# A four-layer graph network written out without loops, with two VectorE operands moved to PSUM

## The edit

`chunks()` becomes a plain Python loop over the 49 chunks, so that all stages are written out: no hardware loop, no registers, no branches; `settle`, `gate` and `turns` go. The program that the compiler gets has 36003 instructions after and 12303 before, 13522 and 4450 of them on VectorE.

The index copies go with the waits on them. The indirect DMAs at L807, L813, L1579 and L2159 take their index columns straight from the tables `SRC`, `IDX2`, `GDST`, `ENDN` and `ENDO`, with a fixed column.

In the relations stage `TYR` becomes bf16. SyncE loads one row of 512 types (1 KB) instead of 256 KB in all partitions; TensorE spreads it over the partitions by a matmul with a row of ones into PSUM bank 4 (`spread_types`, after the chunk's eight message matmuls, for the next chunk), and L1856 reads the types from there. VectorE waits for this with the new semaphore `ty`; TensorE waits for the loaded row and for VectorE's last pick of the chunk before.

In the last stage beta is copied once into PSUM bank 4, and L2120 reads it from there.

```diff
 def chunks(eng, body, peel=1):
-        for k in range(peel):
-            for j in range(U):
-                body(k, j)
-        with eng.Fori(peel, NCH // U - 1) as k:
-            for j in range(U):
-                body(k, j)
-        for j in range(U):
-            body(NCH // U - 1, j)
-        body(NCH // U, 0)
+        for c in range(NCH):
+            body(c // U, c % U)
...
-                    pool.tensor_copy(IC[b][:, 0:4], index[:, bass.ds(c * G, G)]).then_inc(ic, 1)
-                    if l == 0:
-                        pool.tensor_copy(IC[b][:, 4:8], GDST[:, bass.ds(c * G, G)]).then_inc(ic, 1)
-                    pool.wait_ge(ic, (c + 1) * (2 if l == 0 else 1))
-                    settle(pool, turns["pool"])
                     for g in range(G):
                         pool.indirect_dma_start(
                             out=SR[b][:, g, :], out_offset=None, in_=source,
-                            in_offset=bass.IndirectOffsetOnAxis(ap=IC[b][:, g:g + 1], axis=0),
+                            in_offset=bass.IndirectOffsetOnAxis(ap=index[:, c * G + g:c * G + g + 1], axis=0),
...
-        TY = [take(CH) for _ in range(2)]
+        TYS = [take(CH // 2, 1).bitcast(BF16) for _ in range(2)]
+        TY = BK[4]
...
-                    sp.dma_start(TY[b], TYR[0:1, cols].broadcast_to([P, CH])).then_inc(row_ld[b], 16)
+                    sp.dma_start(TYS[b], TYR[0:1, cols]).then_inc(row_ld[b], 16)
...
+                def spread_types(n, k):
+                    b, q = half(n, k)
+                    c = k * 4 + n
+                    te.wait_ge(row_ld[b], q * 32 + 32)
+                    at_least(te, pk, c * ND)
+                    te.matmul(TY[:, :], ones3[0:1, :], TYS[b], start=True, stop=True).then_inc(ty, 1)
...
+                    if c != NCH - 1:
+                        spread_types(j + 1, k)
                     if known(j, k) != 0:
                         turn(j - 1, k)
...
+                    dve.wait_ge(ty, c + 1)
                     for r in BY_DVE:
...
-                        dve.scalar_tensor_tensor(PICK[r % 3], TY[b], float(r), RS[b], ALU.is_equal, ALU.mult).then_inc(pk, 1)
+                        dve.scalar_tensor_tensor(PICK[r % 3], TY[:, :], float(r), RS[b], ALU.is_equal, ALU.mult).then_inc(pk, 1)
...
+        BE = BK[4][:, 0:F]
...
-                    dve.tensor_tensor(NEW[b], NEW[b], be3b[:, :].unsqueeze(1).broadcast_to([P, G, F]), ALU.add).then_inc(nb, 1)
+                    dve.tensor_tensor(NEW[b], NEW[b], BE.unsqueeze(1).broadcast_to([P, G, F]), ALU.add).then_inc(nb, 1)
...
+                dve.tensor_copy(BE, be3b[:, :]).then_inc(bp, 1)
+                dve.wait_ge(bp, 1)
                 chunks(dve, body)
```

More of the change, by code:

```diff
@@ L58, in at_least @@
     eng.wait_ge(sem, value)
-def settle(eng, turns):
-    eng.sem_inc(turns, 1)
 def program(nc, x, src, dst, eattr, etype, W0, as0, ad0, b0, W1n, W1e, a1, W2, b2, g2, be2,
@@ L80, in program @@
     CNR = dram("CNR", (1, EP))
-    TYR = dram("TYR", (1, EP))
+    TYR = dram("TYR", (1, EP), BF16)
     MKB = dram("MKB", (R, EP), BF16)
@@ L104, in end_phase @@
         nc.all_engine_barrier()
-    turns = {name: lasting(f"turns_{name}") for name in ("pool", "sync", "vector", "tensor")}
     HT = sb("HT", [P, EP], F32)
@@ L149, in program @@
     IDX2 = sb("IDX2", [P, NT], I32)
-    IC = [sb(f"IC{i}", [P, 8], I32) for i in range(2)]
     IT = sb("IT", [P, 8], F32)
@@ L239, in _ @@
             sp.wait_ge(v, 1)
-            for row, tile in ((CUB, cUb), (CUR, cU), (CNR, cN), (TYR, fTy)):
+            for row, tile in ((CUB, cUb), (CUR, cU), (CNR, cN), (TYR, fTyb)):
                 sp.dma_start(row.rearrange("a (q j) -> (a q) j", j=256), tile).then_inc(st0, 16)
@@ L293, in _ @@
             link(dve.tensor_copy(cUb, cU))
+            link(dve.tensor_copy(fTyb, fTy))
             dve.wait_ge(wloads, total_loads - 16 * 11)
@@ L407, in chunks @@
     def chunks(eng, body, peel=1):
-        for k in range(peel):
-            for j in range(U):
-                body(k, j)
-        with eng.Fori(peel, NCH // U - 1) as k:
-            for j in range(U):
-                body(k, j)
-        for j in range(U):
-            body(NCH // U - 1, j)
-        body(NCH // U, 0)
+        for c in range(NCH):
+            body(c // U, c % U)
     def sync_wait(sp, sem, value):
         at_least(sp, sem, value)
-        if not isinstance(value, int):
-            settle(sp, turns["sync"])
-    def gate(eng, name, count):
-        if not isinstance(count, int):
-            settle(eng, turns[name])
     def half(n, k):
@@ L1406, in phase_c @@
             ("weights_loaded", "mask_loaded", "rows_loaded", "rows_stored", "rows_scattered"))
-        (hp, ms, ag, zm, ze, zr, el, tp, nw, ic, fl) = (sem(f"c{l}_{n}") for n in
+        (hp, ms, ag, zm, ze, zr, el, tp, nw, fl) = (sem(f"c{l}_{n}") for n in
             ("projected", "messages", "summed", "below_zero", "exp", "above_zero", "elu", "turned", "rows_new",
-             "index_columns", "slot_column"))
+             "slot_column"))
         with nc.Block() as block:
@@ L1573, in body @@
                         at_least(pool, sc[b], q * 64)
-                        pool.tensor_copy(IC[b][:, 0:4], ENDN[:, bass.ds(c * G, G)]).then_inc(ic, 1)
-                        pool.wait_ge(ic, c + 1)
                         pool.wait_ge(nw, c + 1)
-                        settle(pool, turns["pool"])
                         for g in range(G):
                             pool.indirect_dma_start(
-                                out=T2[:, :], out_offset=bass.IndirectOffsetOnAxis(ap=IC[b][:, g:g + 1], axis=0),
+                                out=T2[:, :], out_offset=bass.IndirectOffsetOnAxis(ap=ENDN[:, c * G + g:c * G + g + 1], axis=0),
                                 in_=NEW[b][:, g, :], in_offset=None, bounds_check=EP + N - 1, oob_is_err=False).then_inc(sc[b], 16)
@@ L1733, in body @@
                     c = k * 4 + j
+                    if c == 0:
+                        spread_types(0, 0)
                     at_least(te, ag, c - 1)
@@ L1954, in phase_last @@
         sq, nb = sem("l_squares"), sem("l_plus_beta")
-        (hd, xh, sm, gs, gd, mp, sp_, so, ag, qq, sd, rz, o, nw, ic) = (sem(f"l_{n}") for n in
+        bp = sem("l_beta_in_psum")
+        BE = BK[4][:, 0:F]
+        (hd, xh, sm, gs, gd, mp, sp_, so, ag, qq, sd, rz, o, nw) = (sem(f"l_{n}") for n in
             ("h_dst", "x_plus_h", "both_summed", "s_weighted", "d_weighted", "messages", "self_message", "self_evacuated", "summed",
-             "centred", "std", "rstd", "scaled", "rows_new", "index_columns"))
+             "centred", "std", "rstd", "scaled", "rows_new"))
         QL = [Q[:, 2 * i:2 * i + 2, :].rearrange("p a (b f) -> p (a b) f", b=2) for i in range(2)]
@@ L2153, in scatter @@
                     at_least(pool, sc[b], q * 64)
-                    pool.tensor_copy(IC[b][:, 0:4], ENDO[:, bass.ds(c * G, G)]).then_inc(ic, 1)
-                    pool.wait_ge(ic, c + 1)
                     pool.wait_ge(nw, c + 1)
-                    settle(pool, turns["pool"])
                     for g in range(G):
                         pool.indirect_dma_start(
-                            out=out, out_offset=bass.IndirectOffsetOnAxis(ap=IC[b][:, g:g + 1], axis=0),
+                            out=out, out_offset=bass.IndirectOffsetOnAxis(ap=ENDO[:, c * G + g:c * G + g + 1], axis=0),
                             in_=NEW[b][:, g, :], in_offset=None, bounds_check=N - 1, oob_is_err=False).then_inc(sc[b], 16)
```

12 lines of the change are left out of this document (5 added, 7 removed).

## What the kernel has to compute

```python
h = jnp.maximum(_layernorm(x), 0.0); x = x + gat(h, edges)             # layer 0: attention, 4 heads, ELU
h = jnp.maximum(_layernorm(x), 0.0); x = x + gat_e(h, edges, eattr)    # layer 1: attention with edge features
h = jnp.maximum(_layernorm(x), 0.0); x = x + relations(h, edges, type) # layer 2
h = jnp.maximum(_layernorm(x), 0.0); x = x + gat3(h, edges)            # layer 3: attention, self loops

# layer 2: each edge's message is W[type] @ h[src] + b[type]; sum by end node
H = jnp.einsum('nd,rhd->nrh', entity_emb, W)
out = zeros.at[dst].add(H[src, edge_type] + b[edge_type])
x = out + entity_emb                         # then layernorm, * gamma + beta
# layer 3, at its end
ln = ln_gamma * (out - mu) * jax.lax.rsqrt(var + LN_EPS) + ln_beta
return jax.nn.relu(ln) + x
```

## Baseline

| | |
|---|---|
| median of 3 runs | 4532.09 us (4531.82 to 4541.57) |
| profiled execution, its span | 4530.8 us, 62655 instructions |
| PE / PEld busy | 3005.7 / 1416.4 us (66 / 31%) |
| DVE busy | 3421.9 us (76%) |
| ACT busy | 2284.2 us (50%) |
| POOL busy | 2775.9 us (61%) |
| bytes moved by DMA | 752.23 MB, 166 GB/s |

### Profiler output for the unedited kernel

One profiled execution on the slowest core, in us unless ns is written; L12 is line 12 of the kernel. 1 busy time (PEld: TensorE's weight loads), 2 busy tenths in 40 slices (PEclk: granted clock), 3 DMA queues, 4 the chain that ended last, 5 costly groups with the idle time before them and its releaser, 6 DMA issues. The chain is left out here.

```text
span 4530.8 us, 62655 instructions
## 1 busy us (share of the span) xinstructions
PE 3005.7 (66%) x8663; PEld 1416.4 (31%) x8663; DVE 3421.9 (76%) x11837; ACT 2284.2 (50%) x6945; POOL 2775.9 (61%) x2661
## 2 busy tenths in 40 slices
PE   2555542444988855677677767777777688378886
PEld 1222211111433323344344433333333333133343
DVE  3333336554899979999888979999999522489997
ACT  0222211112777746888788856666666554223332
...
GB/s 95 258 256 258 259 190 122 178 172 122 129 126 125 127 103 142 180 180 181 150 140 138 140 117 145 140 146 143 142 147 140 87 141 141 81 268 281 274 280 196
DMA packets 749215, 752.23 MB, mean 166 GB/s; under 512 B 98800, under 2 KB 531296, under 8 KB 749074
## 3 DMA queue, kind: packets, MB, share of 16 engines
...
HBM read 499.57 MB, written 254.16 MB: 166 GB/s over the span
## 5 line engine op out<-in xcount | busy, mean ns | idle before, releaser
L807 POOL DMA_INDIRECT ARENA<-T,IC x588 | 602.3, 1024 | 260.7 <-issue 141.0
L736 PE MATMUL Q<-WW,U3T 128*128 128x256 f32 x1568 | 512.9, 484 | 0.0
L633 POOL TENSOR_TENSOR X<-X,be2b 128x512 f32<-128x512 f32 x196 | 253.5, 1293 | 262.3 <-ACT UU L703 175.0
L736 PEld LDWEIGHTS Q<-WW,U3T 128*128 128x128 f32 x1568 | 356.7, 239 | 164.9 <-issue 107.9
L1740 PE MATMUL BK<-ARENA,W2T 128*128 128x512 f32 x392 | 284.8, 843 | 171.9 <-DVE ARENA L1856 171.9
L670 ACT ACTIVATE U<-X,SMnm,SMr 128x128 f32<-128x128 f32 x784 | 320.9, 481 | 68.3 <-DVE SMnm L557 68.3
L935 DVE BATCH_NORM_STATS2 STS<-ARENA 128x128 f32 (+1 forms) x784 | 169.2, 277 | 202.4 <-DMA ARENA<-T,IC 202.4
L2159 POOL DMA_INDIRECT out_dram<-ARENA,IC x196 | 246.8, 1259 | 119.8 <-DVE ARENA L2123 68.5
L921 DVE TENSOR_TENSOR X<-X,c0b 128x512 f32<-128x512 f32 x196 | 136.4, 697 | 231.9 <-DMA X<-in_x_dram 230.1
L925 DVE BATCH_NORM_STATS2 STS<-ARENA 128x128 f32 (+1 forms) x784 | 169.1, 277 | 175.4 <-DMA ARENA<-in_x_dram,IC 117.5
L999 PE MATMUL BK<-ident,ARENA 128*128 128x128 f32 x588 | 108.8, 316 | 290.5 <-DMA ARENA<-in_x_dram,IC 253.0
...
## 6 DMA issues: line engine op xcount, KB each, us to landing
...
T<-X SPq DMA_DIRECT2D x196, 258.0 KB, 3.5
ARENA<-T SPq DMA_DIRECT2D x196, 258.0 KB
X<-T SPq DMA_DIRECT2D x196, 258.0 KB
T<-X SPq DMA_DIRECT2D x196, 256.0 KB, 2.8
X<-in_x_dram SPq DMA_DIRECT2D x195, 256.0 KB, 4.2
out_dram<-O SPq DMA_DIRECT2D x195, 256.0 KB, 2.5
...
```

What stands on the lines that cost most here:

```text
L633: pool.tensor_tensor(x, x, be2b[:, :].unsqueeze(1).broadcast_to([P, G, F]), ALU.add).then_inc(d_xb, 1)
L736: last = te.matmul(Q[:, g, :], U3T[s5 % 2][:, g * P:(g + 1) * P], WW3[:, :], start=False, stop=g % 2 == 1)
L807: pool.indirect_dma_start(out=SR[b][:, g, :], out_offset=None, in_=source, in_offset=bass.IndirectOffsetOnAxis(ap=IC[b][:, g:g + 1], axis= ...
```

## Timing with the edit

The kernel now needs 6.9% less time.

The changed kernel takes 4226.74 us, the median of 4 runs (4205.16 to 4234.8), against 4535.98 us before on the same chip (4531.82 to 4541.57). The ratio is 0.9315, its 95% interval 0.9288 to 0.9341: 6.9% less. The forecast was 4277, from 4150 to 4390. The profiled execution spans 4225.9 us, 304.9 less than the one of before.

What follows compares the result with a forecast made beforehand. The prediction took GpSimd as busiest in gather and scatter stages, VectorE as filling phase A of layer 1, relations and the last stage. Gains 34 + 37 + 29 + 20 + 5 + 105 + 25 = 255 us gave about 4277 us, range 4150 to 4390.

Steps and rivals of the forecast that it cites:

- the middle taken for a full DMA share: Phase A of layer 0: 10.8 us a chunk at DMA share 0.93, between 10.4 and 11.4; 29 us gained, 5 to 50.
- Phase C of layer 0: Dropping copy and wait gains 37 us, 30 to 43, with nothing else near 5.7 us a chunk.
- Phase A of layer 2: Loses the index copy where GpSimd has slack: 5 us gained, 0 to 20.
- Nothing in layer 1: Phase A of layer 1: losing the index copy gains nothing, as GpSimd has slack there.
- I cost the loop's own instructions at nothing: Stages other than phase A of layer 1: loop instructions go to sequencers while the full engine still has work; no gain.
- The picks: Relations: four L1856 a chunk fall from 1215 to 677 ns with types in PSUM; 105 us gained.
- The step that was open, L1829: Relations: VectorE reaches L1829 earlier; from 41 us saved to 25 more, taken as no change.
- The instruction behind the beta add: Last stage: L2123 takes over the wait for GpSimd's additions; 10.1 us a chunk, 25 us gained, 0 to 80.
- PSUM frees the operation: Its rival, chance 0.08: picks and beta add still wait for GpSimd, the 105 and 25 are gone; 4407 us.
- The gathers and scatters have another limit: Rival, chance 0.10: in GpSimd's three stages DMA engines or consumers take up the 100 us from copies; 4377 us.
- the collisions that could fall well: Rival, chance 0.08: L618 and L1829 run free of GpSimd, last stage becomes VectorE's own; 4121 us.
- Code that is written out isn't fetched late: Its rival, chance 0.04: late-fetched straight code brings 2.7 us stalls to all eight stages; 4535 us and up.

Runs made afterwards that it cites:

- 2: The changed kernel with types and beta back in SBUF, so written out and without the index copies: 4386.24 us, ratio 0.9678 to the kernel before.
- 1: The kernel before with all chunks written out in place of the hardware loops, index copies, types and beta kept: 4469.04 us, ratio 0.9849.
- 9: The changed kernel storing and reloading only 32 of 128 features of the gathered end rows of phase A, layer 0: 4200.29 us in one run.
- 6: The changed kernel with four buffers of finished rows instead of two in phase C of layer 0: 4200.19 us in one run.
- experiment 5: The kernel before with GpSimd's four picks in the relations cut to the first 8 of 512 columns: 4461.75 us in one run.
- experiment 7: The changed kernel with the last stage's beta add writing its result to a free PSUM bank: 4177.08 us in one run.
- 3: The kernel before with only the type row moved to PSUM, loops and copies kept: 4423.26 us, ratio 0.9754.

## Looking back

### Why the prediction came out as it did

The sign and the largest term held; the time came out 50 us below the forecast and inside the range. The stages together saved 295 us for a forecast of 255: every term but one came out at or above its forecast, and phase C of layer 0, second in the forecast, below.

*Index copies.* Phase A of layer 3: 34, measured 34.6 in the change and 33 for the copies alone (2 against 1). Phase A of layer 0: 29, measured 34.8; the middle taken for a full DMA share was too wary, as GpSimd's own turn of 10.3 was nearly reached (10.7, and 10.4 in 9). **Phase C of layer 0 missed:** "Nothing else is near 5.7 us a chunk" was wrong. The loop through two buffers, in which VectorE waits for a scatter to land and GpSimd for the rows that VectorE then writes, is near: GpSimd's turn went from 6.60 to 6.07 us, 19 us by VectorE's mark and 26 by GpSimd's in place of 37, and with four buffers it came to 5.68 (6). *Phase A of layer 2* saved 17.7 us for 5, inside its 0 to 20; the copies alone give 14 (2 against 1). GpSimd's slack did not make the copies free there; why stays open. Chance has a part in it, as the stage took 441.9 us in experiment 5, with loops and copies, and 452 to 459 in the other kernels that copy.

**"Nothing in layer 1" missed, and so did "I cost the loop's own instructions at nothing".** The loops cost 53 us in phase A of layer 1 and 16 in four other stages (1); without its copy, GpSimd's additions met L618 again, 21 us back (2). The stalls at L925 went as said, 21.6 us. That the forecast of 20 for that stage stands near the 29.8 measured is luck beyond them: two effects that it had not weighed cancel, and the stage differs by up to 18 us between kernels that have the same code there (2).

*Relations.* The picks: 105 forecast, and 1215 to 671 ns is 107. The step that was open, L1829, fell the good way, 0.8 us a chunk; L547, not thought of, took 0.5 of it back; the loop gave 7 more. The stage gave 124.8. The matmul and the new wait cost nothing that can be seen.

*Last stage.* The instruction behind the beta add took over the wait, 1773 ns, and the turn is 9.95 where 10.1 was worked out: 33.8 for 25. The Trainium skill, "SBUF — State Buffer", section "SBUF: two separate sides", has a VectorE instruction with two SBUF inputs and a GpSimd instruction that reads SBUF exclude each other for the whole instruction. The traces agree, with 1773 ns here and 691 in experiment 7.

*Rivals.* PSUM frees the operation (3, 7). The gathers and scatters have another limit in one of the three stages (6) and a small one in phase A of layer 0 (9), not in phase A of layer 3. Of the collisions that could fall well L1829 did and L618 did not. Code that is written out isn't fetched late where it would show: the profile's row of instruction fetches after, to read beside the 119 packets of 0.97 MB before (packets, MB, share),

```profile
q14 instruction: 227, 1.86, 0.1%
```

shows twice the packets, and VectorE has no idle stretch without a releaser over 0.7 us. The Trainium skill, "Runtime: NRT & Kernel Launch", section "Instruction fetch mechanics", has straight code fetched ahead and a far branch wait; the traces agree, with stalls of 2.4 to 3.4 us at eight turns of one loop and none after. That those stalls were fetches, and not other work at the loop's end, no run here shows.
